# Attention scores from two 64-row tiles of the array, keys laid out in blocks of four heads

**Profile.** One profiled execution on the slowest core, in us unless ns is written; L12 is line 12 of the kernel. 1 busy time (PEld: TensorE's weight loads), 2 busy tenths in 40 slices (PEclk: granted clock), 3 DMA queues, 4 the chain that ended last, 5 costly groups with the idle time before them and its releaser, 6 DMA issues.

```text
span 631.7 us, 13076 instructions
## 1 busy us (share of the span) xinstructions
PE 536.4 (85%) x3490; PEld 467.6 (74%) x3491; DVE 255.2 (40%) x1103; ACT 267.1 (42%) x987; POOL 222.7 (35%) x197
## 2 busy tenths in 40 slices
PE   2526899999989997997138999999999999999990
PEld 1223778888767876785128999999999999999980
DVE  1568677777666766653301112212112112122110
ACT  1014868777666766763103322333222333222320
POOL 2388103322542244224612333343333333333320
PEclk9658999999998999996559999999999999999996
DMA  8932002021211112021244666555666556665515
GB/s 250 339 104 68 1 18 85 18 93 35 76 39 63 67 34 72 30 84 43 69 151 152 180 195 202 173 166 168 186 200 193 167 166 173 195 200 180 166 20 147
DMA packets 50800, 78.46 MB, mean 124 GB/s; under 512 B 10336, under 2 KB 39280, under 8 KB 50576
## 3 DMA queue, kind: packets, MB, share of 16 engines
q1 hardware_dynamic: 39104, 66.28, 30.0%
q0 software_dynamic: 8592, 10.58, 10.0%
q10 hardware_dynamic: 3072, 1.23, 0.8%
HBM read 68.27 MB, written 11.90 MB: 127 GB/s over the span
## 4 chain that ended last, share of the span: by engine, by line
PE 72%; issue 8%; DMA 5%; DVE 4%; POOL 4%; ACT 2%; ACTq 1%; another core or an unknown queue 1%; SPq 0%; POOLq 0%; DVEq 0%
PE psVO L893 21%; PE psS L883 12%; PE psP L883 11%; PE psS L739 7%; PE psCX L759 6%; PE psQK L716 5%; PE psP L749 4%; PE psVO L727 2%; PE psVO L769 2%; DMA xw<-in_x 2%; POOL meta_dram L384 2%; DVE prob L1023 2%; POOL fold L417 1%; PE psQK L871 1%; ACT prob L552 1%
## 5 line engine op out<-in xcount | busy, mean ns | idle before, releaser
L893 PE MATMUL psVO<-xw,prob 128*128 x624 | 141.5, 380 | 1.7 <-DVE prob L1222 0.8
L893 PEld LDWEIGHTS psVO<-xw,prob 128*128 128x128 f32 x624 | 115.5, 190 | 16.8 <-issue 2.6
L458 POOL DMA_INDIRECT sum_dram<-prob,dst_now x39 | 61.7, 1581 | 151.7 <-DVE prob L1227 143.1
L552 ACT ACTIVATE prob<-prob,smin 128x128 f32<-128x128 f32 x256 | 99.6, 396 | 14.4 <-DVE smin L1023 14.3
L637 ACT ACTIVATE prob<-psS,b1T 128x128 f32<-128x128 f32 x160 | 45.9, 368 | 125.8 <-PE psS L883 125.8
L375 POOL TENSOR_TENSOR rstd<-ve,minus_half 128x1 f32<-128x1 f32 x32 | 31.9, 997 | 148.9 <-DVE ve L984 148.9
L637 ACT ACTIVATE prob<-psP,b1T 128x128 f32<-128x128 f32 x152 | 43.5, 368 | 92.0 <-PE psP L883 92.0
L883 PEld LDWEIGHTS psS<-prob,w1c 128*128 128x128 f32 x640 | 76.1, 195 | 1.9 <-DVE prob L1217 0.9
L883 PE MATMUL psS<-prob,w1c 128*128 128x128 f32 x640 | 76.3, 278 | 0.5 <-DVE prob L1217 0.5
L739 PE MATMUL psS<-kbd,qkT 128*128 128x512 f32 x128 | 70.9, 638 | 6.2 <-DVE smin L1023 4.6
L1023 DVE CUSTOM_DVE_ANT_0 prob<-psS,relb 128x128 f32<-128x128 f32 x256 | 59.2, 287 | 39.8 <-PE psS L739 31.7
(11 more groups left out here) (152 smaller groups left out, 606.1 us busy)
## 6 DMA issues: line engine op xcount, KB each, us to landing
w1c<-in_L_ffn_W SPq DMA_DIRECT2D x39, 1024.0 KB, 5.1
xw<-in_x SPq DMA_DIRECT2D x16, 512.0 KB, 9.3
xw<-in_L_ffn_W SPq DMA_DIRECT2D x8, 1024.0 KB, 5.3
sum_dram<-h_all SPq DMA_DIRECT2D x17, 128.0 KB
xn_dram<-xn SPq DMA_DIRECT2D x16, 128.0 KB
out<-sum_dram SPq DMA_DIRECT2D x4, 512.0 KB, 6.1
kbd<-rel_dram ACTq DMA_DIRECT2D x1, 1024.0 KB, 11.5
relb<-in_L_ffn_b SPq DMA_DIRECT2D x1, 1024.0 KB, 5.6
```

Source lines behind the costliest of these rows:

```text
L458: pool.indirect_dma_start(out=sum_dram.ap()[:, :], out_offset=bass.IndirectOffsetOnAxis(ap=dst_now[:, 0:1], axis=0), in_=yout, in_offset=N ...
L552: i = act.activation(blk, blk, ACT.Exp, bias=smin[:, k:k + 1], scale=-1.0, accum_out=ssum[:, k:k + 1])
L893: i = pe.matmul(psVO[:, 0:D], hT[u][:, c * P:(c + 1) * P], xw2[:, bass.ds(e * (HC * D) + c * D, D)], start=(c == 0), stop=(c == HC - 1))
```

**Old kernel.**

| | before |
|---|---|
| median of 3 runs | 634.64 us |
| the profiled execution: its time | 633.44 us |
| its span | 631.7 us |
| granted TensorE clock, mean share | 0.929 |
| PE busy | 536.4 us (85%) |
| DVE busy | 255.2 us (40%) |
| ACT busy | 267.1 us (42%) |
| POOL busy | 222.7 us (35%) |
| PE in score matmuls (line 739) | 70.9 us, 128 instructions |
| VectorE bias and minimum (line 1023) | 59.2 us, 256 instructions |
| ScalarE exponentials (line 552) | 99.6 us, 256 instructions |

**Reference program.**

```python
q = shape(hidden_states @ Wq.T)      # (16 images, 16 heads, 128, 16)
k = shape(hidden_states @ Wk.T)
v = shape(hidden_states @ Wv.T)
scores = jnp.einsum('bhqd,bhkd->bhqk', q, k) * SCALING + position_bias
attn = jax.nn.softmax(scores, axis=-1)
ctx = jnp.einsum('bhqk,bhkd->bhqd', attn, v)
return ctx.transpose(0, 2, 1, 3).reshape(b, s, D_MODEL) @ Wo.T
```

**Change tried.** The key tile is laid out with four 128-column blocks for each chunk instead of eight: block n of chunk w holds head 8w+n in partitions 0 to 63 and head 8w+4+n in partitions 64 to 127. The mask for this is the sum of the two halves of the old mask. A score block is now a matmul over 64 partitions: the even block of a chunk contracts partitions 0 to 63, the odd block partitions 64 to 127. In TensorE's queue the two blocks of a chunk stand next to each other: blocks 0 and 1 where block 0 stood, blocks 2 and 3 behind the turn of the context and of the next normalised image, where block 3 stood.

```diff
--- before.py
+++ after.py
@@ -26,6 +26,7 @@
 HPC = P // HD
 CH = 4
 NCH = HEADS // CH
+HALF = P // 2
 TOKH = 32
 E, H, TOPK = 8, 1024, 2
 HC = H // P
@@ -97,6 +98,7 @@
         before = sb("before", [P, P])
         ones = sb("ones", [P, P])
         hmask = sb("hmask", [P, HPC])
+        hmask_half = sb("hmask_half", [P, CH])
         tb1 = sb("tb1", [TOKH, 1])
         tb2 = sb("tb2", [P, G])
         tsel = sb("tsel", [P, G * B])
@@ -247,9 +249,11 @@
             eng.wait_ge(qk_sb, b + 1)
             if later(b):
                 eng.wait_ge(s_ps, NCH * b)
+            if eng.engine == nc.gpsimd.engine and isinstance(b, int):
+                eng.wait_ge(dv_const, 3)
             eng.tensor_tensor(
-                chunks(kbd[:, c * HPC * S:(c + 1) * HPC * S], HPC, S),
-                under(qkT[:, (DC + c) * S:(DC + c + 1) * S], HPC), over(hmask[:, :], S), ALU.mult) \
+                chunks(kbd[:, c * CH * S:(c + 1) * CH * S], CH, S),
+                under(qkT[:, (DC + c) * S:(DC + c + 1) * S], CH), over(hmask_half[:, :], S), ALU.mult) \
                 .then_inc(k_sb[c], 1)
 
         def own_wait(eng):
@@ -735,8 +739,8 @@
                     pe.wait_ge(rel_sb, 5)
                 else:
                     pe.wait_ge(s_min, NCH * b + c - 1)
-                w = c // (NCH // DC)
-                pe.matmul(psS[c % 2][:, :], qkT[:, w * S:(w + 1) * S], kbd[:, c * CH * S:(c + 1) * CH * S],
+                w, r = c // 2, slice(c % 2 * HALF, (c % 2 + 1) * HALF)
+                pe.matmul(psS[c % 2][:, :], qkT[r, w * S:(w + 1) * S], kbd[r, w * CH * S:(w + 1) * CH * S],
                           start=True, stop=True).then_inc(s_ps, 1)
 
             def context(b, u, c):
@@ -821,20 +825,17 @@
                     values(i - 1, 1)
                 if front:
                     scores(i, 0)
+                    scores(i, 1)
                 if back:
                     context(i - 1, 1 - u, 3)
                     values(i - 1, 2)
-                if front:
-                    scores(i, 1)
-                if back:
                     values(i - 1, 3)
                 if late:
                     turn_xn2(i - 2, batch)
-                if front:
-                    scores(i, 2)
                 if back or nxt:
                     turn_both(i + 1)
                 if front:
+                    scores(i, 2)
                     scores(i, 3)
                 if late:
                     gate_logits(i - 2)
@@ -932,6 +933,8 @@
             dve.memset(ones[:, :], 1.0).then_inc(dv_const, 1)
 
             dve.wait_ge(gp_const, 16)
+            dve.tensor_tensor(hmask_half[:, :], hmask[:, 0:CH], hmask[:, CH:HPC], ALU.add).then_inc(dv_const, 1)
+            dve.wait_ge(dv_const, 3)
             dve.tensor_scalar(pad_slot, pad_slot, P - 1, None, ALU.bitwise_and).then_inc(pad_ok, 1)
             dve.wait_ge(pad_ok, 1)
             dve.tensor_scalar(chunks(padrecs, LROWS, META)[:, :, 2:3], pad_slot.unsqueeze(2), float(N_TOK),
```

**After the run.** The kernel now needs 2.3% more time.

The changed kernel is slower. The ratio to the kernel before is 1.0228, with a 95% interval of 1.0157 to 1.0298, which is about 14 us on a median of 633.48 us (10 runs); that it is slower is clear of the noise, that it is slower by over 2% is not. The median of all 10 runs of the changed kernel is 653.43 us (642.21 to 655.61); six of them, the slow ones at 653.4 us and more with a granted clock of 0.879 to 0.891, are left out of the ratio, which may therefore understate a loss that comes from the clock.

A forecast was written before the change was run, and what follows sets the result against it. TensorE was taken as the bound, ScalarE close behind. The second pair's +0.6 us, less a context vector some 0.3 us earlier, gave +0.3 us an image, times 16 about +4 to +5 us: 638 us, range 627 to 649.

The forecast's parts named there:

- +0.3 us an image: Net per image: second pair behind the turn +0.6 us, context vector ready some 0.3 us earlier; times 16 about +4 to +5 us.
- TensorE sets the pace: Where the change acts, TensorE was taken as the bound, busy for the whole stretch of the image shown, ScalarE close behind.
- Only the middle two of four passes overlap, a pair takes 1.6 us: Score blocks in TensorE's queue: a pair takes three passes, about 1.6 us instead of 2.15, saving 1.1 us an image.
- Changes of array mode could add to it: On TensorE, changes of array mode could add to the net cost an image; no size given.
- The first pair delays the transposes by 0.5 us: Blocks 0 and 1 delay group 3's transposes; the pT copy and the exponentials behind it come about 0.5 us later.
- the second pair behind the turn costs 0.6 us: Blocks 2 and 3 both stand behind the turn of ctx_n, 1.6 us instead of 1.02 for block 3 alone: +0.6.
- -0.2 us an image: Net per image if both score blocks of a pair overlapped fully, in place of +0.3.
- The masking falls to about half, but ends no wait: Key masking falls from 1.23 us to about half, but a wait on it ends nothing in this stretch.
- The rival: No overlap of tiles: pairs 2.2 us, copies and second pair shift 1.6 us an image, 660 us; slower by over 2%: 0.20.

**Why the prediction was right in direction and wrong in its steps.**

The prediction was 638 us in a range of 627 to 649, slightly slower than before. The measured ratio of 1.0228 is about 648 us, at the end of the range, while the median of all runs, 653.43 us, lies outside. It gave 0.20 to a slowdown of over 2% and 0.68 to a time within 2%; the interval of the ratio, 1.0157 to 1.0298, does not decide between them. That the kernel came out slower, and not far from the number, was luck: the overlap that the sum made too small turned its +0.3 us an image into a gain, and a term that the sum did not have, the clock, turned the gain into a loss.

**The main cause.** The change shortens an image at full clock (13.42 to 13.06 us) and loses more than that because TensorE's clock is at 1.2 GHz much more often: 36.5 us against 13.8 us of the stretch from 57 to 290 us. In the profiled executions, the six images whose clock fell by 0.10 or more cost 10.7 us and the eight others gave back 3.8. Two parts of the change take clock. One is the new order of TensorE's queue: with full blocks in that order, and nothing else changed, 30.3 us ran at half clock, an image at full clock took 13.86 us, and the ratio to before was 1.0236, as much as that of the whole change. The other is the array work that the overlap takes away. Against that run the tiles make an image 0.8 us shorter, but the mean clock of the runs is between 0.879 and 0.912 instead of between 0.911 and 0.923, so that nothing is gained. That the missing work brings the clock down is shown with the second pair moved forward, ahead of the turn of the context: when every overlapping pair was issued twice, the half-clock time fell from 38.4 to 10.2 us and the clock of the runs rose from between 0.890 and 0.910 to between 0.926 and 0.940.

**TensorE sets the pace.** This held before the change: TensorE is busy throughout the image that was read, and with less of its work the image got shorter. After the change it holds no longer by itself: TensorE is busy for 12.65 of 13.06 us, and one full matmul more in each image made it only 0.06 us longer.

**Only the middle two of four passes overlap, a pair takes 1.6 us.** Wrong: four passes take 1.13 us, so both blocks overlap whole. The first passes of the two blocks start within 0.01 us of each other, so none waits for a neighbour of the other tile. The Trainium skill says in "TensorE: Matmul & The Clock Gate", Part 3, that matmuls in different row groups run concurrently; the trace agrees, 1.13 us for two blocks against 1.10 for one.

**Changes of array mode could add to it.** They are visible, and small. The weight load behind a pair no longer runs ahead: it starts at 156.86 with 0.76 us of idle before it, just as the pair ends, where before the change it began 0.6 us before the block ended (154.59 against 155.17). The matmuls follow with no gap. The Trainium skill has a change of tiling mode drain TensorE, in "TensorEngine Tiling (Array Packing)", Key Properties; the late weight load (0.76 us of idle) is in keeping with it, and a gap between the matmuls does not show.

**The first pair delays the transposes by 0.5 us, the second pair behind the turn costs 0.6 us; net +0.3 us an image.** The mechanism was sized for the partial overlap. With full overlap the prediction named -0.2 us an image, and the trace gives -0.36. The order does cost time when there is no overlap: the same order with full blocks has images of 13.86 us, +0.44. The late place of the second pair is a small part of that at full clock: put early, with full blocks, the images took 13.82 us. In the whole time it shows with tiles, 1.0228 late against 1.0112 early, with intervals that just overlap.

**The masking falls to about half, but ends no wait.** It fell from 1.225 to 0.69 us. No run changed it alone, so that it ends no wait is not shown. VectorE then waited longer for the scores: 48.2 us of idle time before the bias and minimum, against 39.8.

**The step that was missing.** The sum took 1.00 as the clock of every image, from one image that had it, and put the clock at nothing. It moves far with small changes to TensorE's queue: with the order alone changed the kernel spent 30.3 us at half clock, and with the order of before but half-height score matmuls, each alone, 130.2 us and 717.61 us in all. In that last run the clock fell while TensorE was busy 2.00 of 2.00 us, so the busy row does not foretell the clock. The Trainium skill, in "TensorE: Matmul & The Clock Gate", What's actually happening, ties the clock to how busy TensorE has been recently. The runs agree in part: issuing the pairs twice brought the clock back (0.926 to 0.940), but in the run of 717.61 us it went to 0.50 behind rows that were full.

**The rival.** The strongest way to a clear slowdown was that the tiles don't overlap at all, with a shift of 1.6 us an image and 660 us. They do overlap, and the price was too high as well: full blocks in the same order, which don't overlap, took 646.21 us, with 0.44 us more an image at full clock and the rest from the clock.

**What stays open.** Doubling the pairs held the clock, while adding one full matmul of about 1 us an image to the changed kernel did not (43.1 us at half clock, 642.79 us). The two differ in amount of added work, in the place of the second pair, and in that the doubled pair waits for both of its buffers, and no run separates these. It was not tried whether doubling restores the clock with the second pair late. Why the order of full blocks takes clock is not shown either. Nor is the split between order and thinner work exact: with full blocks the late order has 30.3 us at half clock, with tiles 36.5, each from one profiled execution, and the runs of one kernel differ in clock by up to 0.03.

**What to carry to other kernels.**

When TensorE is nearly always busy at 2.4 GHz, a change that takes work from it, or only moves its work, can lower its clock; list the granted clock of every image or tile before and after, not only of one. An overlap of small matmuls is worth what the engines behind it can take up: here 2.0 us an image of TensorE's score matmuls (four blocks of 1.02 to 1.10 us became two pairs of 1.13) gave 0.36 us. Do not split a matmul over array rows without its partner beside it in the queue: here it took as long as the full one, and the clock went down. Try the new order of the queue by itself too: here it cost as much as the whole change.

**What the runs showed of the hardware.**

- Two float32 matmuls of 64 rows and 512 columns, on different halves of the array's rows, take 1.13 us together when they stand next to each other in the queue, and their passes begin two by two; alone, one takes 1.12 us.
- Half-height score matmuls with nothing beside them brought the clock down in this kernel, though TensorE stayed busy: mean clock 0.817 against 0.93, time 717.61 us against 631.17.
- Issuing each overlapping pair twice brought the clock from between 0.890 and 0.910 to between 0.926 and 0.940.
- Most stretches at half clock lasted 3.4 us and cost the image 1.3 us (14.40 against 13.06) to 1.8 us (15.69 against 13.86); longer ones lasted 6.8 or 10.2 us.
